# Rope's add moved from GpSimd to an accumulating DMA, norms read through a PSUM bank, orders replanned

### Which function is being tuned?

```python
x = x + 0.5 * ffn(layernorm(x))        # two layers of _layer
x = x + attention(layernorm(x))        # one head, causal, 1024 keys
x = x + 0.5 * ffn(layernorm(x))

def _layer(x, wqkv, qs, ksc, wo, lg, lb, w1, b1, w2, b2):
    h = shift_token(x)                 # upper 64 channels from the token before
    q, k, v = split(h @ wqkv)          # 8 heads of 64
    q, k = l2norm(q) * qs, l2norm(k) * ksc
    q, k = rotary_xpos(q, k)           # q*cos*scale + rotate_half(q)*sin*scale, k with 1/scale
    o = local_attention(q, k, v)       # windows of 64, each sees itself and the one before
    x = x + o @ wo
    h = layer_norm(shift_token(x)) * lg + lb
    a, g = split(h @ w1 + b1)          # 341 each
    return x + (a * gelu(g)) @ w2 + b2
```

### Which lines change?

Five parts. (1) rope_b gets two buffers; both adds of a tile (L1110) become one DMA, begun by POOL once both products are there, that reads rope_b and adds it into rope_a (512 KB a tile). (2) ACT copies the 16 inverse norms of a tile into the PSUM bank that held k, and DVE's "roped" multiplies by them from there; that bank is given back after "roped" and no longer after the product with sin. (3) The gain and bias of the feed-forward norm are folded in set-up: DVE scales w1 by ln_g, 6 one-column matmuls per layer compute w1's share of ln_b for b1; nT becomes one plain copy, and its rest is taken from PSUM. (4) V_SLOTS goes from 4 to 3. (5) The scheduler has new costs, new dependences, all new biases and a rule that keeps five stages of DVE and POOL from overlapping in its model, so all engines' orders and the banks come out otherwise.

```diff
-V_SLOTS, E_SLOTS = 4, 2
+V_SLOTS, E_SLOTS = 3, 2
...
-        add("v", s, m, "PE", 705, [("lo", s, m), lane("mix", lane3)], age, ["v"])
+        add("v", s, m, "PE", 705, [("lo", s, m), lane("mix", lane2)], age, ["v"])
...
-        add("add_q", s, m, "POOL", 1230, [("rope_q", s, m)], age)
-        add("add_k", s, m, "POOL", 1230, [("rope_k", s, m)], age)
+        add("sum", s, m, "POOL", 1000, [("rope_q", s, m), ("rope_k", s, m)], age)
+        add("landed", s, m, "SP", 1, [("sum", s, m)], age)
-        add("inv", s, m, "POOL", 3220, [("sums", s, m), of("roped", two)], age)
-        add("roped", s, m, "DVE", 1160, [("inv", s, m), ("add_q", s, m), ("add_k", s, m)], age)
+        add("inv", s, m, "POOL", 3290, [("sums", s, m), of("inv_out", two)], age)
+        add("inv_out", s, m, "ACT", 110, [("inv", s, m), ("rope_k", s, m)], age)
+        add("roped", s, m, "DVE", 1160, [("inv_out", s, m), ("landed", s, m)], age)
...
+                if key[0] in LOCKED:
+                    cost += max(0, ports["POOL" if e == "DVE" else "DVE"] - now)
+                    ports[e] = now + cost
...
-BIAS = {"down": 1.75, "exp0": 1, ...
+BIAS = {"attend": -4.5, "down": 3.5, "exp0": 2.25, ...
+LOCKED = ("i_norm", "ff_norm", "g_norm", "pass_out", "scale")
-DRAINED_BY = {... "k": "rope_k", ... "ffT": "nT", ...
+DRAINED_BY = {... "k": "roped", ... "ffT": "nT_lo", ...
...
-        rope_b = sb("rope_b", [P, 2 * INNER])
+        rope_b = sb("rope_b", [P, RING, 2 * INNER])
...
+            for lay in range(LAYERS):
+                for part in range(2):
+                    for c, (at, _) in enumerate(HID_CHUNKS):
+                        j = (lay * 2 + part) * N_CHUNKS + c
+                        first = part * HID + at
+                        mm = pe.matmul(banks[0][:, j:j + 1], w1_raw[lay][:, first:first + P], ln_b[:, lay:lay + 1], start=True, stop=True)
+            mm.then_inc(bias_sums, 1)
...
+                if stage == "inv_out":
+                    act.wait_ge(products_k, k + 1)
+                    act.wait_ge(inv_norm_ready, k + 1)
+                    act.activation(bank("k", s, m)[:, 0:2 * HEADS], inv_norm[:, k % RING, :], ACT.Copy).then_inc(inv_in_bank, 1)
...
-                    act.activation(nT_hi[:, :], b[:, :], ACT.Identity, bias=ln_b[:, lay:lay + 1], scale=ln_g[:, lay:lay + 1])
-                    ins = act.activation(nT[:, :], b[:, :], ACT.Identity, bias=ln_b[:, lay:lay + 1], scale=ln_g[:, lay:lay + 1])
-                    ins.then_inc(nT_ready, 1)
+                    act.activation(nT_hi[:, :], b[:, :], ACT.Copy).then_inc(nT_ready, 1)
...
-                    if k:
-                        dve.wait_ge((added_q, added_k)[j], k)
+                    if k >= RING:
+                        dve.wait_ge(added[k % RING], 16 * (k // RING))
...
-                    dve.wait_ge(inv_norm_ready, k + 1)
-                    inv = inv_norm[:, k % RING, :].unsqueeze(2).to_broadcast([P, 2 * HEADS, HEAD_D])
+                    dve.wait_ge(added[k % RING], 16 * (k // RING + 1))
+                    dve.wait_ge(inv_in_bank, k + 1)
+                    inv = bank("k", s, m)[:, 0:2 * HEADS].unsqueeze(2).to_broadcast([P, 2 * HEADS, HEAD_D])
...
-                    dve.tensor_tensor(nT_lo[:, :], nT[:, :], nT_hi[:, :].bitcast(fp32), ALU.subtract).then_inc(nT_lo_ready, 1)
+                    dve.tensor_tensor(nT_lo[:, :], bank("ffT", s, m)[:, :], nT_hi[:, :].bitcast(fp32), ALU.subtract).then_inc(nT_lo_ready, 1)
...
-                if stage in ("add_q", "add_k"):
-                    j = ("add_q", "add_k").index(stage)
-                    pool.wait_ge((products_q, products_k)[j], k + 1)
-                    cols = slice(j * INNER, (j + 1) * INNER)
-                    pool.tensor_tensor(rope_a[:, k % RING, cols], rope_a[:, k % RING, cols], rope_b[:, cols],
-                                       ALU.add).then_inc((added_q, added_k)[j], 1)
+                if stage == "sum":
+                    pool.wait_ge(products_q, k + 1)
+                    pool.wait_ge(products_k, k + 1)
+                    pool.dma_start(rope_a[:, k % RING, :], rope_b[:, k % RING, :], accum_op=ALU.add).then_inc(added[k % RING], 16)
```

More of the change, by code:

```diff
@@ L32 @@
 H_SLOTS, K_SLOTS = 3, 3
-V_SLOTS, E_SLOTS = 4, 2
+V_SLOTS, E_SLOTS = 3, 2
 W1_COLS = HID + N_CHUNKS * P
-SET_UP = 3 + 4 * LAYERS + 2 * LAYERS
+SET_UP = 3 + 4 * LAYERS + 2 * LAYERS + 1
 LOADS = 6
@@ L160, in local_tile @@
         g = m // GROUP
-        two, lane2, lane3 = local_before(s, m, 2), m - 2, m - 3
-        one = local_before(s, m, 1)
+        two, lane2 = local_before(s, m, 2), m - 2
         def of(stage, tile):
@@ L183, in local_tile @@
         add("v_shift", s, m, "SP", 150, [("v_out", s, m), lane("mix", lane2)], age)
-        add("rope_q", s, m, "DVE", 1200, [("sq_q", s, m), of("add_q", one)], age)
-        add("rope_k", s, m, "DVE", 1200, [("sq_k", s, m), of("add_k", one)], age)
-        add("add_q", s, m, "POOL", 1230, [("rope_q", s, m)], age)
-        add("add_k", s, m, "POOL", 1230, [("rope_k", s, m)], age)
+        add("rope_q", s, m, "DVE", 1200, [("sq_q", s, m), of("landed", two)], age)
+        add("rope_k", s, m, "DVE", 1200, [("sq_k", s, m), of("landed", two)], age)
+        add("sum", s, m, "POOL", 1000, [("rope_q", s, m), ("rope_k", s, m)], age)
+        add("landed", s, m, "SP", 1, [("sum", s, m)], age)
         add("sums", s, m, "DVE", 1240, [("sq_k", s, m)], age)
-        add("inv", s, m, "POOL", 3220, [("sums", s, m), of("roped", two)], age)
-        add("roped", s, m, "DVE", 1160, [("inv", s, m), ("add_q", s, m), ("add_k", s, m)], age)
+        add("inv", s, m, "POOL", 3290, [("sums", s, m), of("inv_out", two)], age)
+        add("inv_out", s, m, "ACT", 110, [("inv", s, m), ("rope_k", s, m)], age)
+        add("roped", s, m, "DVE", 1160, [("inv_out", s, m), ("landed", s, m)], age)
         add("tq", s, m, "PE", 440, [("roped", s, m), of("scores", two)], age, ["tq"])
@@ L200, in local_tile @@
         add("inv_sum", s, m, "DVE", 110, [("exp1", s, m), of("scale", two)], age)
-        add("scale", s, m, "POOL", 1990, [("inv_sum", s, m)], age)
+        add("scale", s, m, "POOL", 1940, [("inv_sum", s, m)], age)
         add("tp0", s, m, "PE", 440, [("scale", s, m), ring_m], age, ["p0"])
@@ L223, in feed_forward @@
         add("ffT", s, f, "PE", 440, [("ff_norm", s, f), up], age, ["ffT"])
-        add("nT", s, f, "ACT", 1350, [("ffT", s, f)], age)
+        add("nT", s, f, "ACT", 490, [("ffT", s, f)], age)
         add("nT_lo", s, f, "DVE", 620, [("nT", s, f)], age)
@@ L300, in play @@
         idle_at = {e: 0 for e in DELAY}
+        ports = {"DVE": 0, "POOL": 0}
         events, now, table = {}, 0, "exp"
@@ L343 @@
 TURN_TABLE = 3
[L344 to L351, removed]
@@ L352 @@
-DRAINED_BY = {"xT": "lo", "q": "rope_q", "k": "rope_k", "v": "v_out", "tq": "qT", "tk": "kT", "s0": "exp0", "s1": "exp1",
[1 row of a table removed]
+BIAS = {"attend": -4.5, "down": 3.5, "exp0": 2.25, "exp1": 1.5, "ffT": -5, "ff_add": 0.5, "ff_norm": 0.25,
+        "ff_rstd": -4.75, "ff_shift": -3.5, "ff_stats": -1.75, "g_T": 6, "g_exp": -1.5, "g_k": -3.75,
+        "g_k_out": 0.75, "g_max": -5.25, "g_mix": 2, "g_nT": 2, "g_norm": 1.25, "g_pT": 2.5, "g_q": 5.5,
+        "g_q_out": 2, "g_rstd": 2.25, "g_scores": 1, "g_stats": -5, "g_tp": 1, "g_v_out": -1.5, "gelu0": 4.25,
+        "gelu1": 5.75, "gelu2": 2, "hi": 4.5, "hid0": -5.25, "hid1": -3, "hid2": 0.75, "i_norm": -4.5,
+        "i_rstd": 4.75, "i_stats": 0.25, "inv": -1, "inv_out": -6, "inv_sum": -5, "k": 2.25, "kT": 2.5,
+        "landed": -2.25, "lo": -0.5, "load_x": -1, "max0": 2, "max1": 2.75, "mix": 3, "nT": 3.75, "nT_lo": -1.75,
+        "oT": -2.25, "pT0": 5, "pT1": -3.25, "pass_out": 0.25, "q": 2.5, "qT": 1.25, "rope_k": -0.5, "rope_q": -0.25,
+        "roped": 0.5, "scale": 0.5, "scores": -5.5, "sq_k": -0.25, "store": -1.75, "sum": -5.5, "sums": 0.5,
+        "tk": -2.75, "tp0": 3.25, "tp1": -2, "tq": -2.75, "up0": -5.25, "up1": -3.5, "up2": -0.5, "v": 4.5,
+        "v_out": 1.5, "v_shift": -0.75, "wo": -4.75, "xT": -5.75}
@@ L354 @@
+LOCKED = ("i_norm", "ff_norm", "g_norm", "pass_out", "scale")
+DRAINED_BY = {"xT": "lo", "q": "rope_q", "k": "roped", "v": "v_out", "tq": "qT", "tk": "kT", "s0": "exp0", "s1": "exp1",
[1 row of a table added]
               "gate2": "gelu2", "lin0": "hid0", "lin1": "hid1", "lin2": "hid2", "ff": "ff_add", "GxT": "g_nT",
@@ L446, in build @@
         normed = sb("normed", [P, GROUP, D])
-        nT = sb("nT", [P, GROUP * P])
         nT_hi = sb("nT_hi", [P, GROUP * P], fp32r)
@@ L464, in build @@
         w1_raw = [rope_a[:, lay, 0:W1_COLS] for lay in range(LAYERS)]
+        w1_gained = [squares[:, lay, 0:W1_COLS] for lay in range(LAYERS)]
         cos_raw = g_kT[:, :].rearrange("p (t j d) -> p t j d", t=TILES, j=2)
@@ L478, in build @@
         set_up = sem("set_up")
+        w1_gain_ready = sem("w1_gain_ready")
+        bias_sums = sem("bias_sums")
         zeroed = sem("zeroed")
@@ L487, in build @@
```

(52 more changed lines are left out.)

### What does the profiler show before the change?

One profiled execution on the slowest core, in us unless ns is written; L12 is line 12 of the kernel. 1 busy time (PEld: TensorE's weight loads), 2 busy tenths in 40 slices (PEclk: granted clock), 3 DMA queues, 4 the chain that ended last, 5 costly groups with the idle time before them and its releaser, 6 DMA issues.

```text
span 1640.0 us, 40698 instructions
## 1 busy us (share of the span) xinstructions
PE 1399.1 (85%) x15216; PEld 1136.0 (69%) x15216; DVE 1314.0 (80%) x2661; ACT 1265.1 (77%) x3816; POOL 1116.4 (68%) x768
## 2 busy tenths in 40 slices
PE   1788898899989988888988888999988889898875
PEld 1667676787777777776776766777776777776764
DVE  6886978789787988878878798888986888986762
ACT  2687888777777788877979778887776778897773
POOL 3885878656754887777677679665674667886570
PEclk9899999999999999999999999999998999999988
DMA  5010111101011101112111111110100011111010
GB/s 180 20 34 21 30 34 27 30 20 25 21 24 24 34 21 34 46 27 53 28 27 44 30 46 34 27 24 20 29 23 20 21 27 28 34 40 30 21 33 20
DMA packets 68592, 53.76 MB, mean 33 GB/s; under 512 B 39216, under 2 KB 51888, under 8 KB 68400
## 3 DMA queue, kind: packets, MB, share of 16 engines
q1 hardware_dynamic: 67536, 50.05, 12.8%
q10 hardware_dynamic: 864, 1.12, 0.2%
HBM read 9.20 MB, written 2.10 MB: 7 GB/s over the span
## 4 chain that ended last, share of the span: by engine, by line
DVE 31%; PE 25%; POOL 15%; ACT 12%; issue 8%; SPq 4%; DMA 3%; DVEq 0%; POOLq 0%; ACTq 0%
POOL inv_norm L1116 7%; DVE rope_a L1004 5%; POOL rope_a L1110 5%; ACT probs L851 5%; DVE rope_b L991 4%; DVE rope_a L989 4%; DVE neg_max L1010 3%; PE bank L743 3%; DMA shifted<-y 3%; PE bank L667 3%; PE bank L696 2%; DVE normed L941 2%; PE bank L686 2%; PE bank L717 2%; DVE norm L996 2%
## 5 line engine op out<-in xcount | busy, mean ns | idle before, releaser
L1110 POOL TENSOR_TENSOR rope_a<-rope_a,rope_b 128x512 f32<-128x512 f32 x256 | 368.5, 1446 | 192.1 <-DVE rope_b L991 190.8
L851 ACT ACTIVATE probs<-bank,neg_max 128x128 f32<-128x128 f32 x1024 | 366.8, 385 | 80.9 <-DVE neg_max L1010 79.5
L1116 POOL TENSOR_TENSOR inv_norm<-norm,minus_half 128x16 f32<-128x16 f32 x128 | 376.6, 2942 | 10.7
L1122 POOL TENSOR_TENSOR probs<-probs,inv_sum 128x1024 f32<-128x1024 f32 x128 | 252.4, 1972 | 173.8 <-DVE inv_sum L1016 173.7
L1004 DVE TENSOR_TENSOR rope_a<-rope_a,inv_norm 128x1024 f32<-128x1024 f32 x128 | 224.2, 1751 | 41.7 <-POOL inv_norm L1116 40.4
L851 ACT ACTIVATION_READ_ACCUMULATOR probs<-bank,neg_max 128x1 f32 x1024 | 229.4, 224 | 0.0
L667 PE MATMUL bank<-ident,rope_a 128*128 128x128 f32 x1024 | 155.8, 289 | 72.6 <-DVE rope_a L1004 61.9
L989 DVE TENSOR_TENSOR rope_a<-bank,cos_t 128x512 f32<-128x512 f32 x256 | 174.2, 681 | 49.1 <-ACT squares L825 38.5
L667 PEld LDWEIGHTS bank<-ident,rope_a 128*128 128x128 f32 x1024 | 119.9, 147 | 102.0 <-DVE rope_a L1004 85.1
L659 PE MATMUL bank<-wqkv_lo,hT_hi 128*128 128x512 f32 x384 | 184.1, 479 | 7.3 <-DVE rope_b L991 2.0
L696 PE MATMUL bank<-ident,probs 128*128 128x128 f32 x1024 | 163.8, 288 | 30.5 <-POOL probs L1122 24.1
(11 more groups left out here) (119 smaller groups left out, 3008.9 us busy)
## 6 DMA issues: line engine op xcount, KB each, us to landing
v_even<-v_odd SPq DMA_DIRECT2D x240, 128.0 KB, 2.3
shifted<-y SPq DMA_DIRECT2D x32, 128.0 KB
shifted<-y SPq DMA_DIRECT2D x32, 112.0 KB
y<-in_x SPq DMA_DIRECT2D x8, 256.0 KB, 6.2
x<-in_x SPq DMA_DIRECT2D x8, 256.0 KB, 5.4
out_x<-x SPq DMA_DIRECT2D x8, 256.0 KB, 2.5
probs<-in_wqkv SPq DMA_DIRECT2D x1, 768.0 KB, 6.4
pT<-in_wqkv SPq DMA_DIRECT2D x1, 768.0 KB, 8.1
```

What stands on the lines that cost most here:

```text
L851: ins = act.activation(probs[:, shared_slot("local", s, m), i, :], b[:, c * P:(c + 1) * P], ACT.Exp, bias=neg_max[:, k % RING, i:i + 1], s ...
L1110: pool.tensor_tensor(rope_a[:, k % RING, cols], rope_a[:, k % RING, cols], rope_b[:, cols], ALU.add).then_inc((added_q, added_k)[j], 1)
L1116: pool.tensor_tensor(inv_norm[:, k % RING, :], norm2[:, k % RING, :], minus_half[:, :], ALU.pow).then_inc(inv_norm_ready, 1)
L1122: pool.tensor_tensor(probs[:, slot, :, :], probs[:, slot, :, :], inv, ALU.mult).then_inc(probs_ready, 1)
```

### How long did it take before?

| what | value |
|---|---|
| median of 3 runs | 1639.91 us (1639.22 to 1640.56) |
| profiled execution, its own time | 1641.83 us |
| its span in the profile | 1640.0 us |
| PE busy, PEld busy | 1399.1 us (85%), 1136.0 us (69%) |
| DVE, ACT, POOL busy | 1314.0 us (80%), 1265.1 us (77%), 1116.4 us (68%) |
| mean granted TensorE clock | 0.957 |
| chain that ended last | DVE 31%, PE 25%, POOL 15%, ACT 12%, issue 8% |
| POOL waiting for DVE's rope_b (before L1110) | 190.8 us |
| POOL waiting for DVE's inv_sum (before L1122) | 173.7 us |
| PE waiting for DVE's roped (before L667) | 61.9 us |
| ACT's second normed copy, nT (L867) | 32 x 783 ns |
| DVE's feed-forward normalisation (L941) | 128 x 495 ns |
| 16 DMA engines, queue q1 | 12.8% busy |

### What happened to the run time?

The kernel now needs 2.4% less time.

The changed kernel takes 1601.2 us (median of 4 runs, 1596.5 to 1606.1) against 1639.9 us before: ratio 0.976, 95% interval 0.9735 to 0.9794, 39 us less. The profiled execution took 1600.98 us, its span is 1599.2 us, its mean granted clock 0.961 of 2.4 GHz (0.957 before).

What follows compares the result with a forecast made beforehand. No single engine was taken to bound the kernel; PE was nearest a floor, kept from it by chains through DVE and POOL. 75 us less PE idle time, less 2 us of longer set-up, gave 1567 us, range 1515 to 1620.

Steps and rivals of the forecast that it cites:

- VectorE sheds 90 us: On DVE: 70 us less from the inverse-norm multiply reading PSUM, some 20 us less in normalisations that collide with POOL.
- The normalisations: DVE's normalisations that collide with POOL's work: some 20 us less.
- GpSimd sheds 240 us, ScalarE nothing: POOL loses 368 us of adds, pays 130 us to begin DMAs; ACT loses 25 us, gains about that in small copies.
- The issue: Beginning the accumulating DMA on POOL: put at 1 us each, 130 us in all, with no row pricing it.
- The latency of the add hardly changes; it lands in 4 to 6 us: In rope: 2.9 us of adds before POOL's 2.9 us power become a DMA beside it, landing in 4 to 6 us.
- Of PE's 241 us of idle time, less some 40 at the start and end, a third to two fifths go, 75 us: PE's idle time over the span: a third to two fifths of it outside start and end was to go, 75 us.
- The sum: DVE's 90 us and POOL's 240 do not add, as PE remains; 75 us less PE idle, 2 us longer set-up: 1567 us.
- Set-up is 2 us longer: Before the tiles: longer set-up takes 2 us off the 75 us gain.
- The other side: Accumulating DMA lands after 10 us or more, or POOL's issuing takes 2 us or more, held up: 1700 us; slower 0.09.

### Why was the prediction half right: the mechanisms held, the traffic had no term?

The forecast was 1567 us, 73 less than before, in a range of 1515 to 1620; the kernel took 1601.2 us, 39 less (ratio 0.976, interval 0.9735 to 0.9794). The side and the range held; the gain was little more than half of the forecast one.

**Main cause of the gain.** VectorE and GpSimd slow each other less and GpSimd loses its adds, in orders made for that. With the inverse norms read from SBUF instead of PSUM the changed kernel took 1623.5 us, with the adds on GpSimd instead of the DMA 1626.6, with both undone 1685.7, each time in the same orders. With the old scheduling biases and both mechanisms it took 1681.9. So the mechanisms with the old biases and the new orders without the mechanisms both end above the 1639.9 of before. The folded norm, the second buffer of rope_b, the smaller V_SLOTS and the scheduler's rule that keeps five stages of VectorE and GpSimd apart had no run of their own.

**Main cause of the missing part.** The DMA that took the adds off GpSimd costs 58 us, more than the 34 that are missing: without it and without any add the kernel took 1542.7 us.

**VectorE sheds 90 us.** Held: 93 us (1314.0 to 1220.6). The multiply by the inverse norms fell from 1751 to 1214 ns (70 us forecast, 69 measured), since a PSUM operand keeps it at 1.2 us also beside GpSimd's scaling, which had stretched it to 2.8: in the changed kernel 41 multiplies share time with a scaling and take 1.21 us; with only the operand back in SBUF 43 do and take 1.90. The normalisations, forecast at 20 us less, took 21 less (96 to 75 us); that of the feed-forward fell from 495 to 374 ns, and with the adds back on GpSimd it takes 574, so this part hangs on the adds. The Trainium skill, page "GPSIMD Engine Reference", section "Specifications", has GpSimd's SBUF interfaces shared with VectorE, with contention for VectorE instructions with two SBUF inputs. By that rule the multiply with one input in PSUM should be free of it; the trace agrees, with a longest of 1223 ns in 128, against 3534 ns where only the operand is put back in SBUF.

**GpSimd sheds 240 us, ScalarE nothing.** GpSimd shed 267 us, near enough; ScalarE shed 22 us where none was forecast. The small copies take 25.7 us, as much as the second copy of the norm that is gone (25.1 us), as forecast; beside them the first copy fell from 25.2 to 19.3 us, and 6 table loads fewer (94 instead of 100) save 7.7. The rest was not followed up. The issue was put at 1 us and took 938 ns. A stand-in of 1008 ns on GpSimd in place of the DMA, without traffic, left the kernel at 1538.2 us, as fast as with nothing there (1542.7): work of that length is off the path.

**The latency of the add hardly changes; it lands in 4 to 6 us.** Held: 4.8 us in the median. With the DMA kept and the multiply not waiting for it the kernel took 1591.8 us, so the wait costs some 9 us, little more than the spread of the runs; VectorE waited for a landing in 17 of 128 tiles, 24.5 us in all.

**Of PE's 241 us of idle time, less some 40 at the start and end, a third to two fifths go, 75 us.** This is the step that failed. PE's idle time (span less busy) fell by 31 us, to 210, which is 15% of those 200 (the first and the last 40 us of the trace before hold 51 us of idle time, not 40, which changes little). The sum had a term for when the DMA lands, and none for what its 512 KB a tile do to the other transfers. Without the add PE's idle time is 171 us, 70 less than before, so the third was there, and the kernel takes 1542.7 us. The DMA gives 58 us of time back, some 9 by its own landing and 49 by its traffic. That it is traffic is shown from both sides: GpSimd's cost without traffic is nothing, and with a quarter of the bytes, the same number of packets and the same issue, 13 of the 49 us stay (1555.2 us). The DMA does not stretch the instructions of VectorE and ScalarE, whose busy times differ by 4 and 3 us with it and without. Where it bites is read from the traces and not isolated by a run of its own: the row shift in front of the feed-forward, which at one place of the schedule landed 1.7 us after its third issue and takes 4.0 there with the DMA beside it (median on the chain that ended last: 1.7 and 2.5 us). These landings are 60 us of that chain without the add, 61 with a quarter of the DMA and 89 with the whole of it, so by the chain they are an estimated 29 of the 49 us. VectorE's wait for these shifts is 43, 47 and 75 us. The remaining 20 us lie in places not followed up. The Trainium skill, page "DMA: Bandwidth & Descriptors", section "Issuing engines are not separate DMA queues", says that DMAs of SyncE, ScalarE and GpSimd all run on the same 16 engines and interleave; the trace agrees, as a DMA begun by GpSimd slows one begun by SyncE (the median of 1.7 us becomes 2.5).

**PE's busy time** was taken as fixed by the sum. It is 10 us less in the changed kernel (1399.1 to 1389.4) and 33 less without the add (1366.3), with nearly the same matmuls at a granted clock of 0.957, 0.961 and 0.978. So of the 41 us that the span lost, 31 are idle time and 10 are busy time that the sum did not count.

**Set-up is 2 us longer.** About right: the first transpose starts at 31.4 us instead of 28.6. It waits for VectorE, which scales and splits w1 first; the one-column matmuls, which wait for w1's DMA and take 5.3 us in all, had ended at 25.4 us.

**The new orders** had no term at all and should have had one: the old biases in the changed kernel cost 81 us, and with them the kernel would have been slower than before. No row of the kernel before could have priced them. That the forecast side came true is in this part luck.

**The other side**, 1700 us by a landing of over 10 us or an issue of over 2 us, did not come; the longest landing was 6.9 us.

### What carries over to other kernels?

The DMA that replaced a compute engine's work here was paid for in traffic (49 us) more than in its own landing (9 us), and at least in part by what it did to small DMAs that others wait for. So look at the busy share that such a DMA adds to the 16 engines and at the transfers on the critical path that are issued at the same moment. Where VectorE and GpSimd both stream from SBUF, a broadcast operand of a few columns moved to PSUM can take the longest VectorE instruction out of the conflict for a 0.2 us copy. In this statically ordered kernel a mechanism and its order were one change: test the mechanism with the order kept, and do not judge it in an order that was made for another kernel.

### What did the runs show of the hardware?

- An accumulating DMA from SBUF into SBUF of 128 x 4 KB takes 938 ns to issue on GpSimd, lands in 4.5 to 6.9 us and keeps the 16 engines busy 2.8 us a transfer (22.4% of 1599.2 us over 128). A quarter of the bytes from as many partitions takes the same issue (937 ns), lands in 2.8 us and keeps them busy 0.9 us (7.5% of 1554.6 us over 128).
- GpSimd's own adds feel the conflict too: 1446 ns before, 1406 with both mechanisms undone, 1277 once the multiply beside them reads PSUM.
- Its power of 128x16 numbers does not: 2942, 2940 and 2933 ns in the kernel before, the changed one and the one with the adds back.
